# One-core attention and mixture-of-experts kernel: the pause for the experts put behind step 20 instead of 18, projections moved to the end of odd steps, first rotation inside the opening

## The chip, the cores and the metric

The kernel runs on one core of one Trainium2 chip, as a single launch. The metric is device time in microseconds (us), from one execution or as the median of several. Five instruction queues matter: TensorE (PE; its weight loads are listed apart as PEld), VectorE (DVE), ScalarE (ACT), GpSimd (POOL), and SyncE (SP), which only issues DMA. They meet at semaphores. The records show the granted TensorE clock at two levels, 1.2 and 2.4 GHz (0.50 and 1.00 in the views).

## The reference

x is 2 x 2048 tokens of width 128, in fp32. After a layer normalisation, two branches are added to x: local attention (16 heads of width 8, chunks of 64 tokens, rotated queries and keys, no causal mask) and a mixture of 8 experts of hidden width 512, of which each token takes its two best.

```
xn = layernorm(x)
q, k, v = split(xn @ w_attn.T);  q, k = rope(q), rope(k)       # per chunk of 64, 16 heads
y = softmax(q @ k.T / sqrt(8)) @ v;  attn = y @ w_proj.T
logits = xn @ gate_w + gate_b;  topv, topi = top_k(logits, 2);  we = softmax(topv)
moe = sum over the two experts e of we[e] * (gelu(xn @ W1[e] + b1[e]) @ W2[e] + b2[e])
out = x + attn + moe
```

## The kernel before

The 4096 tokens make 32 tiles of 128. Everything is written out by hand: each engine has its own instruction stream, in program order, with explicit semaphore waits. `everything` sets the order in all of them. It runs **steps** n = -2 ... 35, each of four parts, through `attention(n, part, has)`; a step is a software pipeline in which tile n-1 gets its scores, n-2 its transposed probabilities, n-3 its weighted sum and n-4 its output projection.

*Opening.* DVE takes row statistics, POOL makes 1/sqrt(var), ACT normalises tiles 0 to 27 (DVE the last four) into `xn`, PE transposes groups of four tiles and multiplies them with the gate weights. `keep_transposes` on DVE (L645) copies each group out. PE also transposes the attention weights (L411), ACT copies them (L559), and DVE spreads the rotation tables (L666). The logits are added up in L671.

*Attention.* For a **pair** of tiles, `project` (PE, L430) makes queries and keys in `qk_ps`; DVE multiplies by the tables (`sines` L826, `cosines` L830), swaps halves (`swap` L835) and adds (`turn` L844, into `rot`); ACT makes the masked keys `km` (L572). For a tile, PE makes scores in two halves (L441, the second behind the semaphore `s_half`) and the values (L461), which ACT spreads into `vbd` (L588). DVE takes the row maximum (L862) and subtracts it (L866); PE transposes (L471), ACT takes the exponential (L593), PE forms sums (L486, L492), DVE divides (L874, L884), PE projects (L499), DVE adds to `acc` (L878). In the kernel before, values and the projection of the next pair stand between the two halves of scores.

*Routing.* 34 small DVE instructions (`routing`, L698 to L809) are dealt over steps -2 to 3 by `SHARES`; after the twelfth (`both`, L720) PE counts the tokens of each expert (L418, L419). They yield `pos`, the slot of each token, and `eid`, the expert of each slot tile.

*Experts.* With `pos` known, POOL scatters the tokens into `slot_rows` in DRAM by 128-row indirect DMAs (L347, 64 of them, one behind the other). SP loads the slots back (`xs`). Behind step `EXPERTS_BEHIND` the attention pauses and `experts(k)` runs over 71 **slots** of 128 rows: PE transposes a slot (L516), DVE copies that (L907) and the weights of its expert (L893), PE multiplies (L524, hidden layer; L533, output), ACT applies gelu (L608) and scales (L615), DVE adds the bias (L915), POOL scatters the result (L368). Pairs from `LATE_PAIR` = (EXPERTS_BEHIND + 2) // 2 + 1 on are projected and rotated within this loop, one every twelve slots.

*Tail.* Then the remaining steps run, SP fetches the results of the experts, POOL adds them to `acc` in groups of tiles (L376, L379) and SP stores them.

## Time and profile before

| | us |
|---|---|
| median of 3 runs | 365.13 (364.6 to 365.6) |
| the profiled execution | 364.86 |
| its span, first to last instruction | 363.1 |
| PE busy / DVE busy / ACT busy / POOL busy in it | 308.6 / 276.1 / 202.4 / 177.0 |
| mean granted TensorE clock | 0.94 |

The span falls into an opening, the attention of the first tiles beside POOL's scatter, the expert loop, and the tail. A share of busy time over the whole span mixes these, so each stretch is read by itself.

### The profile page before, as it was taken

What the parts mean: (1) busy time and instruction counts of PE and PEld (TensorE: products, weight loads), DVE (VectorE), ACT (ScalarE), POOL (GpSimd) and SP (SyncE); (2) the same over time, 40 slices, a digit from 0 to 9 for tenths busy, and PEclk for the clock granted to TensorE, in tenths of its full rate; (3) what the DMA queues carried; (4) which work ended last, traced back from release to release, by engine and by line L of the source; (5) the groups of instructions that cost most, each with busy time, mean ns of one, the idle gap of its engine ahead of it and who ended that gap; (6) DMA issues with size and microseconds to landing.
All of it is one profiled execution on the core that took longest, in us unless ns stands there. A gap on an engine that the chain in (4) does not pass through costs nothing.

```text
span 363.1 us, 10240 instructions
## 1 busy us (share of the span) xinstructions
PE 308.6 (85%) x3808; PEld 255.2 (70%) x3808; DVE 276.1 (76%) x587; ACT 202.4 (56%) x616; POOL 177.0 (49%) x169
## 2 busy tenths in 40 slices
PE   0882479889888885999999999999999899999970
PEld 0872146556556554999999999999999666665650
DVE  6867978999999997667759677686686388888860
ACT  3832124454445443676767767767677766666430
POOL 3510007777777772166666656666566538003020
PEclk9996566999999998799999999999999999999995
DMA  8999971111111114022222222222210099102010
GB/s 230 243 222 149 334 177 47 54 53 53 46 54 54 53 54 127 23 58 64 62 78 67 61 74 61 62 67 69 68 45 31 25 248 283 54 2 60 2 47 15
DMA packets 47489, 32.48 MB, mean 89 GB/s; under 512 B 3738, under 2 KB 44221, under 8 KB 47440
## 3 DMA queue, kind: packets, MB, share of 16 engines
q1 hardware_dynamic: 43120, 23.36, 27.9%
q0 software_dynamic: 4320, 8.47, 6.7%
q8 instruction: 31, 0.51, 0.6%
q14 instruction: 18, 0.15, 0.2%
HBM read 16.47 MB, written 15.80 MB: 89 GB/s over the span
## 4 chain that ended last, share of the span: by engine, by line
PE 51%; DVE 18%; POOL 17%; issue 8%; DMA 2%; SPq 1%; POOLq 0%; DVEq 0%
PE t_ps L524 18%; PE y_ps L533 18%; POOL slot_rows L347 17%; DVE sb_mx L862 5%; PE s_ps L441 5%; DVE sb_probs L866 5%; PE m_ps L516 2%; PE qk_ps L430 2%; PE v_ps L461 2%; PE y_ps L404 1%; DMA sb_gbias<-in_L_ffn_gate_b 1%; DVE sb_stats L635 1%; PE t_ps L398 1%; DVE sb_xnT L645 1%; DMA slot_rows<-sb_xn,sb_pos 1%
## 5 line engine op out<-in xcount | busy, mean ns | idle before, releaser
L368 POOL DMA_INDIRECT token_results<-sb_ys,sb_xs x71 | 85.3, 1202 | 65.0 <-ACT sb_ys L615 51.8
L608 ACT ACTIVATE sb_hT<-t_ps,sb_wl 128x128 f32<-128x128 f32 x284 | 81.0, 368 | 43.8 <-PE t_ps L524 42.5
L347 POOL DMA_INDIRECT slot_rows<-sb_xn,sb_pos x64 | 63.2, 987 | 55.4 <-DVE sb_late L798 35.2
L524 PE MATMUL t_ps<-sb_xsT,sb_wl 128*128 128x128 f32 x568 | 76.8, 279 | 0.0
L533 PE MATMUL y_ps<-sb_wl,sb_hT 128*128 128x128 f32 x568 | 76.0, 277 | 0.5 <-DVE sb_ys L915 0.5
L524 PEld LDWEIGHTS t_ps<-sb_xsT,sb_wl 128*128 128x128 f32 x568 | 70.7, 196 | 0.4
L533 PEld LDWEIGHTS y_ps<-sb_wl,sb_hT 128*128 128x128 f32 x568 | 70.0, 194 | 0.6 <-ACT sb_hT L608 0.6
L893 DVE COPY sb_wl<-sb_expert_weights 128x1156 f32 x71 | 54.5, 767 | 20.3 <-issue 20.3
L588 ACT COPY sb_vbd<-v_ps 64x64 f32<-64x64 f32 x128 | 26.4, 206 | 50.7 <-PE v_ps L461 48.8
L441 PE MATMUL s_ps<-sb_km,sb_rot 32*64 32x256 f32 x352 | 32.0, 434 | 19.3 <-DVE sb_probs L866 13.3
L862 DVE TENSOR_REDUCE sb_mx<-s_ps 128x16 f32<-128x1024 f32 x32 | 39.0, 1220 | 10.8 <-PE s_ps L441 10.8
L593 ACT ACTIVATE sb_probsT<-t_ps 128x1024 f32<-128x1024 f32 x32 | 32.8, 1024 | 24.5 <-PE t_ps L471 24.5
L866 DVE TENSOR_TENSOR sb_probs<-s_ps,sb_mx 128x1024 f32<-128x1024 f32 x32 | 39.2, 1224 | 1.1
L471 PEld LDWEIGHTS t_ps<-sb_consts,sb_probs 128*128 128x128 f32 x256 | 28.3, 144 | 12.8 <-issue 12.7
L471 PE MATMUL t_ps<-sb_consts,sb_probs 128*128 128x128 f32 x256 | 36.0, 285 | 0.0
L915 DVE TENSOR_TENSOR sb_ys<-y_ps,sb_wl 128x128 f32<-128x128 f32 x71 | 20.7, 291 | 19.9 <-PE y_ps L533 16.9
L874 DVE RECIPROCAL sb_rsum<-y_ps 128x128 f32<-128x128 f32 x32 | 30.3, 948 | 2.8 <-PE y_ps L492 2.8
L615 ACT ACTIVATE sb_ys<-sb_ys,sb_xs 128x128 f32<-128x128 f32 x71 | 29.4, 416 | 1.1 <-DVE sb_ys L915 1.1
L441 PEld LDWEIGHTS s_ps<-sb_km,sb_rot 32*64 32x64 f32 x352 | 10.3, 139 | 27.8 <-issue 11.0
L379 POOL TENSOR_TENSOR sb_acc<-sb_acc,sb_expert_weights 128x1024 f32<-128x1024 f32 (+2 forms) x6 | 9.8, 1630 | 40.4 <-DVE sb_acc L878 40.3
L572 ACT ACTIVATE sb_km<-sb_rot,sb_consts 128x256 f32<-128x256 f32 x44 | 18.6, 497 | 18.2 <-DVE sb_rot L844 18.2
L516 PE MATMUL m_ps<-sb_consts,sb_xs 128*128 128x128 f32 x71 | 19.9, 280 | 3.8 <-DMA sb_xs<-slot_rows 3.3
(99 smaller groups left out, 377.6 us busy)
## 6 DMA issues: line engine op xcount, KB each, us to landing
slot_rows<-sb_zeros SPq DMA_DIRECT2D x1, 4680.0 KB, 28.9
sb_xs<-slot_rows SPq DMA_DIRECT2D x36, 130.0 KB, 2.3
sb_expert_weights<-in_L_ffn_w SPq DMA_DIRECT2D x1, 2048.0 KB, 33.1
sb_expert_weights<-in_L_ffn_w SPq DMA_DIRECT2D x8, 256.0 KB, 6.3
sb_xn<-token_results SPq DMA_DIRECT2D x3, 512.0 KB, 6.7
sb_expert_weights<-token_results SPq DMA_DIRECT2D x3, 512.0 KB, 8.4
out<-sb_acc SPq DMA_DIRECT2D x3, 512.0 KB, 4.3
sb_acc<-in_L_attn_x SPq DMA_DIRECT2D x3, 384.0 KB, 5.6
```

The lines of the kernel that those rows point to most:

```text
L347: pool.indirect_dma_start(xg_dram, bass.IndirectOffsetOnAxis(ap=pos[:, k, t:t + 1], axis=0), xn[:, t, :], None).then_inc(scattered[h], 16)
L368: pool.indirect_dma_start(y_dram, bass.IndirectOffsetOnAxis(ap=xs[:, u, ICOL:ROW].bitcast(I32), axis=0), ys[:, w, :], None, bounds_check=T ...
L441: mm = pe.matmul(s_ps[cs, NJ * g:NJ * (g + 1), :], rot_of(m // 2)[gs, 0, ks], km[gs, m // 2 % 2, :, ks], start=True, stop=True)
L471: mm = pe.transpose(t_ps[:, s, :], pr[:, n % 2, 2 * s:2 * s + 2, :].rearrange("p h k -> p (h k)"), ident)
L524: mm = pe.matmul(t_ps[:, FC * (m % 2) + f, :], wl[:, m % RING, f * P:(f + 1) * P], xsT[:, m % 2, :], start=True, stop=True)
L533: mm = pe.matmul(y_ps[:, 2, :], hT[:, m % 2, f, :], wl[:, m % RING, W_2 + f * C:W_2 + (f + 1) * C], start=(f == 0), stop=(f == FC - 1))
L593: act.activation(pT[:, b, :, :], t_ps[:, :, :], ACT.Exp, scale=SCALE).then_inc(pT_ready, 1)
L608: ins = act.activation(hT[:, m % 2, f, :], t_ps[:, FC * (m % 2) + f, :], ACT.Gelu, bias=wl[:, m % RING, W_B1 + f:W_B1 + f + 1])
L862: dve.tensor_reduce(mx[:, :], s_ps[:, :, :], AX.X, ALU.max).then_inc(max_done, 1)
L866: dve.tensor_tensor(pr[:, (n - 1) % 2, :, :], s_ps[:, :, :], mx[:, :].rearrange("p (h a) -> p h a", a=1).to_broadcast([P, NJ * NG, CHUNK]) ...
L874: dve.reciprocal(rsum[:, :], y_ps[:, 1, :]).then_inc(rsum_done, 1)
L893: dve.tensor_copy(wl[:, m % RING:m % RING + 1, :], wall[:, bass.ds(e, 1), :]).then_inc(wl_ready, 1)
```

## The change

`EXPERTS_BEHIND` goes from 18 to 20, so that steps 19 and 20 stand ahead of the expert loop, and `LATE_PAIR` from 11 to 12. `expert_steps` puts the first slot step within step 20 (between its parts 2 and 3) and the last two behind part 0 of step 21. On PE the values of a tile now stand ahead of both halves of scores, and the projection of the next pair at the end of odd steps. The first projection and the first sines, cosines and swap stand within the opening, the attention weights are transposed behind group 3 instead of 5, and ACT does the spreading of the tables. The routing's instructions are dealt anew over the same steps. The slot transposes use a bank of `v_ps`. ACT gets two one-element activations (Gelu ahead of the loop, Exp ahead of its end). At the end of the loop the three waits of PE move to the three places that need them. The routing's table is shown by its one line.

```diff
@@ -233,10 +234,9 @@
             for n in range(-2, TILES + LAG):
                 for part in range(4):
                     attention(n, part, lambda s: 0 <= n - s < TILES)
+                    for k in expert_steps(n, part):
+                        experts(k, lambda s: 0 <= k - s < SLOT_TILES)
                 between(n)
-                if n == EXPERTS_BEHIND:
-                    for k in range(SLOT_TILES + EXPERTS_LAG):
-                        experts(k, lambda s: 0 <= k - s < SLOT_TILES)
...
@@ -382,6 +382,14 @@
...
-                if g == TILES // 4 - 3:
+                if g == 3:
                     pe.wait_ge(wraw_in, 48)
                     for s in range(4):
                         pe.transpose(s_ps[:, 2 * s:2 * s + 2, :], raw[:, s, :], ident)
                     pe.transpose(m_ps[:, 0, 0:E * FC], raw[0:E * FC, 4, :], kc[0:E * FC, K_ID:K_ID + E * FC]).then_inc(wT_done, 1)
+                if g == 6:
+                    pe.wait_ge(wT_copied, WT_COPIES)
+                    project(0)
...
             def attention(n, part, has):
-                if n == -2 and part == 0:
-                    pe.wait_ge(wT_copied, WT_COPIES)
                 if part == 0:
+                    if has(2):
+                        wait_from(pe, vbd_ready, n - 2)
+                        if n == EXPERTS_BEHIND + 1:
+                            pe.wait_ge(xsT_ready, SLOT_TILES)
+                        pe.matmul(v_ps[:, 0, :], xnT[:, (n - 2) * P:(n - 1) * P], wv[:, :], start=True, stop=True).then_inc(v_done, 1)
...
                         pe.wait_ge(km_ready, 2 * ((n - 1) // 2) + 2)
                         wait_from(pe, sub_done, n - 1)
                         scores(n - 1, (0, 2)).then_inc(s_half, 1)
-                    if n % 2 == 0 and (n + 2) // 2 < LATE_PAIR:
-                        project((n + 2) // 2)
                 if part == 1:
-                    if has(2):
-                        wait_from(pe, vbd_ready, n - 2)
-                        pe.matmul(v_ps[:, 0, :], xnT[:, (n - 2) * P:(n - 1) * P], wv[:, :], start=True, stop=True).then_inc(v_done, 1)
...
                     wait_from(pe, pT_ready, n - 2)
+                    if n == EXPERTS_BEHIND + 1:
...
                         wait_from(pe, yT_ready, n - 3)
+                        if n == EXPERTS_BEHIND + 1:
+                            pe.wait_ge(biased, SLOT_TILES)
...
+                    if n % 2 == 1 and (n + 3) // 2 < LATE_PAIR:
+                        project((n + 3) // 2)
             def experts(n, has):
                 if n == 0:
-                    pe.wait_ge(acc_done, EXPERTS_BEHIND - 3)
+                    pe.wait_ge(vbd_ready, EXPERTS_BEHIND - 1)
...
-                    pe.transpose(m_ps[:, 0, :], xs[:, n % XS_RING, 0:C], ident).then_inc(xsT_done, 1)
+                    pe.transpose(v_ps[:, 1, :], xs[:, n % XS_RING, 0:C], ident).then_inc(xsT_done, 1)
...
+            def copy_tables():
+                act.wait_ge(consts_in, 16)
+                for f in range(2):
+                    src = kc[:, K_COS + f * CHUNK:K_COS + (f + 1) * CHUNK].rearrange("p (a t) -> p a t", a=1)
+                    act.copy(table[:, f, :, :].rearrange("p s (c t) -> p (s c) t", c=4),
+                             src.to_broadcast([P, 8, CHUNK])).then_inc(table_ready, 1)
...
             for t in range(BY_DVE):
+                if t == 4:
+                    copy_tables()
+                if t == 20:
+                    copy_raw_weights()
...
+                if n == 0:
+                    act.activation(warm[:, 0:1], kc[0:1, K_ID:K_ID + 1], ACT.Gelu)
+                if n == SLOT_TILES + 1:
+                    act.activation(warm[:, 1:2], kc[0:1, K_ID:K_ID + 1], ACT.Exp)
...
-            for g in range(5, TILES // 4):
-                keep_transposes(g)
-            dve.wait_ge(consts_in, 16)
-            for f in range(2):
-                src = kc[:, K_COS + f * CHUNK:K_COS + (f + 1) * CHUNK].rearrange("p (a t) -> p a t", a=1)
-                dve.tensor_copy(table[:, f, :, :].rearrange("p s (c t) -> p (s c) t", c=4),
-                                src.to_broadcast([P, 8, CHUNK])).then_inc(table_ready, 1)
+            keep_transposes(5)
+            keep_transposes(6)
+            dve.wait_ge(table_ready, 2)
+            sines(0)
+            keep_transposes(7)
+            cosines(0)
+            swap(0)
...
-            SHARES = (8, ROUTE_BOTH - 8, 8, 6, 6, ROUTE_END)
+            SHARES = ((1, 2, 2, 1), (1, 2, 2, 1), (0, 4, 2, 2), (1, 2, 2, 1), (1, 2, 2, 1), (1, 2, 2, ROUTE_END))
...
-                    if n % 2 == 1 and (n + 1) // 2 < LATE_PAIR - 1:
+                    if n % 2 == 1 and 0 < (n + 1) // 2 < LATE_PAIR - 1:
                         swap((n + 1) // 2)
                 if part == 1:
-                    if n % 2 == 0 and (n + 2) // 2 < LATE_PAIR:
+                    if n % 2 == 0 and 0 < (n + 2) // 2 < LATE_PAIR:
                         sines((n + 2) // 2)
...
-EXPERTS_BEHIND = 18
...
 LATE_PAIR = (EXPERTS_BEHIND + 2) // 2 + 1
...
+def expert_steps(n, part):
+    if (n, part) == (EXPERTS_BEHIND, 2):
+        return range(1)
+    if (n, part) == (EXPERTS_BEHIND, 3):
+        return range(1, SLOT_TILES + 1)
+    if (n, part) == (EXPERTS_BEHIND + 1, 0):
+        return range(SLOT_TILES + 1, SLOT_TILES + EXPERTS_LAG)
+    return range(0)
```

What moved is seen in the order of the instructions. DVE at the end of the opening, from the last copies of transposes to the second instruction of the routing (sb_logits is the sum of the gate's products, rope_products are sines and cosines, sb_sw the swap), before:

```order
L645 COPY sb_xnT<-t_ps 128x512 x3
L666 COPY sb_rope_table<-sb_consts 128x512 x2
L671 TENSOR_TENSOR sb_logits<-y_ps,sb_gbias 128x256
L698 TENSOR_REDUCE sb_best<-sb_logits 128x32
L701 TENSOR_TENSOR sb_work<-sb_logits,sb_best 128x256
L826 TENSOR_TENSOR sb_rope_products<-qk_ps,sb_rope_table 128x512
```

and the same place after:

```order
L669 COPY sb_xnT<-t_ps 128x512 x2
L676 TENSOR_TENSOR sb_rope_products<-qk_ps,sb_rope_table 128x512
L669 COPY sb_xnT<-t_ps 128x512
L680 TENSOR_TENSOR sb_rope_products<-qk_ps,sb_rope_table 128x512
L685 STREAM_SHUFFLE sb_sw<-sb_rope_products 128x512
L709 TENSOR_TENSOR sb_logits<-y_ps,sb_gbias 128x256
L736 TENSOR_REDUCE sb_best<-sb_logits 128x32
```

The first pair's three instructions went ahead of the logits, and the two table copies left the engine.

PE in the attention ahead of the pause, from the output projection of an odd step (m_ps) over the scores (s_ps), the projection of a pair (qk_ps) and the values (v_ps) of the even step behind it, before:

```order
L499 MATMUL m_ps<-sb_wp,sb_yT 128x128
L441 MATMUL s_ps<-sb_km,sb_rot 64x256 x4
L430 MATMUL qk_ps<-sb_xnT,sb_wqk 128x256 x2
L461 MATMUL v_ps<-sb_wv,sb_xnT 128x128
L441 MATMUL s_ps<-sb_km,sb_rot 64x256 x4
L471 MATMUL t_ps<-sb_consts,sb_probs 128x128 x8
```

and after:

```order
L508 MATMUL m_ps<-sb_wp,sb_yT 128x128
L390 MATMUL qk_ps<-sb_xnT,sb_wqk 128x256 x2
L458 MATMUL v_ps<-sb_wv,sb_xnT 128x128
L446 MATMUL s_ps<-sb_km,sb_rot 64x256 x8
L477 MATMUL t_ps<-sb_consts,sb_probs 128x128 x8
```

Projection and values went ahead of the scores, whose two halves now follow each other.

DVE at the pause, from the last subtraction ahead of it (sb_probs) to the second slot's copy (sb_xsT), where sb_wl is an expert's weights and sb_rsum, sb_acc and sb_yT are the division and the output sum of a step's last part, before:

```order
L866 TENSOR_TENSOR sb_probs<-s_ps,sb_mx 128x1024
L874 RECIPROCAL sb_rsum<-y_ps 128x128
L878 TENSOR_TENSOR sb_acc<-sb_acc,m_ps 128x128
L884 TENSOR_TENSOR sb_yT<-y_ps,sb_rsum 128x128
L890 TENSOR_LOAD sb_eid
L890 ISA x2
L893 ISA
L893 COPY sb_wl<-sb_expert_weights 128x1156
L907 COPY sb_xsT<-m_ps 128x128
```

and after:

```order
L887 TENSOR_TENSOR sb_probs<-s_ps,sb_mx 128x1024
L911 TENSOR_LOAD sb_eid
L911 ISA x2
L914 ISA
L914 COPY sb_wl<-sb_expert_weights 128x1156
L928 COPY sb_xsT<-v_ps 128x128
L911 TENSOR_LOAD sb_eid
L911 ISA x2
L914 ISA
L914 COPY sb_wl<-sb_expert_weights 128x1156
L895 RECIPROCAL sb_rsum<-y_ps 128x128
L899 TENSOR_TENSOR sb_acc<-sb_acc,m_ps 128x128
```

The step's last three instructions went behind the second copy of weights.

## Rows read from the trace of the kernel before

**Rows 1.** Stretches: length, busy time of PE PEld DVE ACT POOL, clock, DMA, GB/s.
```profile
63.00:137.00 74.00, 63.57 (x1091) 43.02 (x1090) 67.97 (x105) 37.01 (x98) 55.99 (x61) 1.00 0.17 54
...
139.00:142.30 3.30, 0.04 (x1) 0.00 (x0) 2.45 (x5) 0.96 (x1) 0.00 (x0) 0.97 0.38 101
142.30:148.80 6.50, 5.98 (x27) 5.74 (x28) 3.56 (x8) 2.28 (x8) 0.00 (x0) 0.50 0.50 123
...
288.00:344.70 56.70, 53.66 (x989) 35.24 (x989) 47.46 (x65) 34.65 (x91) 16.39 (x9) 1.00 0.39 104
```
**Rows 2.** Timeline (start, length, engine, line, operation, [idle before <- releaser]): scatter, first slot.
```profile
54.64 1.18 POOL L347 DMA_INDIRECT slot_rows<-sb_xn,sb_pos  x1 [35.25 <-DVE sb_late L798]
...
142.35 0.45 PE L516 MATMUL m_ps<-sb_consts,sb_xs 128*128 128x128 f32 x1 [3.31 <-DMA sb_xs<-slot_rows]
```
**Rows 3.** Timeline of DVE, from the logits to the third pair's sines.
```profile
25.25 0.42 DVE L671 TENSOR_TENSOR sb_logits<-y_ps,sb_gbias 128x256 f32<-128x256 f32 x1 [0.66 <-PE y_ps L404]
...
35.71 0.43 DVE L726 COPY sb_place<-y_ps 128x256 f32<-128x256 f32 x1 [2.17 <-PE y_ps L419]
...
37.42 0.69 DVE L826 TENSOR_TENSOR sb_rope_products<-qk_ps,sb_rope_table 128x512 f32<-128x512 f32 x1 [0.56 <-PE qk_ps L430]
...
48.18 0.69 DVE L826 TENSOR_TENSOR sb_rope_products<-qk_ps,sb_rope_table 128x512 f32<-128x512 f32 x1 [1.70 <-PE qk_ps L430]
```
**Rows 4.** Timeline of DVE in the attention ahead of the pause: one pair.
```profile
62.68 1.22 DVE L862 TENSOR_REDUCE sb_mx<-s_ps 128x16 f32<-128x1024 f32 x1
...
72.09 0.69 DVE L826 TENSOR_TENSOR sb_rope_products<-qk_ps,sb_rope_table 128x512 f32<-128x512 f32 x1 [0.70 <-PE qk_ps L430]
...
73.30 1.22 DVE L862 TENSOR_REDUCE sb_mx<-s_ps 128x16 f32<-128x1024 f32 x1
```
**Rows 5.** Timeline at the pause: last subtraction, weights of slot 0, hidden layers of slots 1 and 2.
```profile
138.26 1.23 DVE L866 TENSOR_TENSOR sb_probs<-s_ps,sb_mx 128x1024 f32<-128x1024 f32 x1
...
141.51 0.76 DVE L893 COPY sb_wl<-sb_expert_weights 128x1156 f32 x1 [0.82 <-issue]
...
145.44 1.91 PE L524 MATMUL t_ps<-sb_xsT,sb_wl 128*128 128x128 f32 x8
...
149.01 1.06 PE L524 MATMUL t_ps<-sb_xsT,sb_wl 128*128 128x128 f32 x8
```
**Rows 6.** Timeline at the loop's end: hidden layers of slots 68, 69; outputs of 69, 70; maximum.
```profile
278.47 1.06 PE L524 MATMUL t_ps<-sb_xsT,sb_wl 128*128 128x128 f32 x8
...
280.36 1.06 PE L524 MATMUL t_ps<-sb_xsT,sb_wl 128*128 128x128 f32 x8
...
283.04 1.06 PE L533 MATMUL y_ps<-sb_wl,sb_hT 128*128 128x128 f32 x8
...
284.58 1.13 PE L533 MATMUL y_ps<-sb_wl,sb_hT 128*128 128x128 f32 x8 [0.47 <-DVE sb_ys L915]
...
287.98 1.22 DVE L862 TENSOR_REDUCE sb_mx<-s_ps 128x16 f32<-128x1024 f32 x1 [1.95 <-PE s_ps L441]
```
**Rows 7.** Timeline of PE and DVE in one step of the tail, and its last maximum.
```profile
295.57 0.49 PE L461 MATMUL v_ps<-sb_wv,sb_xnT 128*128 128x128 f32 x2
295.99 0.66 PE L441 MATMUL s_ps<-sb_km,sb_rot 32*64 32x256 f32 x8
...
296.72 1.23 DVE L862 TENSOR_REDUCE sb_mx<-s_ps 128x16 f32<-128x1024 f32 x1 [0.68 <-PE s_ps L441]
...
298.63 0.49 PE L499 MATMUL m_ps<-sb_wp,sb_yT 128*128 128x128 f32 x2
...
299.35 0.45 PE L441 MATMUL s_ps<-sb_km,sb_rot 32*64 32x256 f32 x4 [0.23 <-DVE sb_probs L866]
...
344.75 1.22 DVE L862 TENSOR_REDUCE sb_mx<-s_ps 128x16 f32<-128x1024 f32 x1 [0.68 <-PE s_ps L441]
```
**Rows 8.** Timeline at 1.2 GHz: both halves of a tile's scores with nothing between them.
```profile
37.31 2.35 PE L441 MATMUL s_ps<-sb_km,sb_rot 32*64 32x256 f32 x16
...
38.53 0.30 PEld L441 LDWEIGHTS s_ps<-sb_km,sb_rot 32*64 32x64 f32 x8 [0.92 <-PE s_ps L441]
```

More of the change, by code:

```diff
@@ L384, in _, with project @@
             ident = kc[:, K_ID:K_ID + P]
+            def project(pair):
+                wait_from(pe, prod_done, pair)
+                for s in range(2):
+                    mm = pe.matmul(qk2_ps[:, s, :], wqk[:, s, :], xnT[:, 2 * pair * P:2 * (pair + 1) * P], start=True, stop=True)
+                mm.then_inc(qk_done, 1)
             pe.wait_ge(consts_in, 16)
@@ L422, in route_counts @@
                     pe.wait_ge(route, ROUTE_READ)
-            def project(pair):
-                wait_from(pe, prod_done, pair)
-                for s in range(2):
-                    mm = pe.matmul(qk2_ps[:, s, :], wqk[:, s, :], xnT[:, 2 * pair * P:2 * (pair + 1) * P], start=True, stop=True)
-                mm.then_inc(qk_done, 1)
             def scores(m, groups):
@@ L549, in _, with copy_raw_weights @@
         def _(act):
+            def copy_tables():
[4 more added lines that the diff above has]
+                             src.to_broadcast([P, 8, CHUNK])).then_inc(table_ready, 1)
+            def copy_raw_weights():
+                act.wait_ge(wT_done, 1)
+                for s, to in enumerate((wqk[:, 0, :], wqk[:, 1, :], wv[:, :], wp[:, :])):
+                    act.copy(to.rearrange("p (a c) -> p a c", a=2), s_ps[:, 2 * s:2 * s + 2, :]).then_inc(wT_copied, 1)
+                act.copy(wall[:, :, W_B1:W_2], m_ps[:, 0, 0:E * FC].rearrange("p (e f) -> p e f", e=E)).then_inc(wT_copied, 1)
             for t in range(BY_DVE):
+                if t == 4:
+                    copy_tables()
+                if t == 20:
+                    copy_raw_weights()
                 act.wait_ge(mshift_ready, sum(t >= p for p in PARTS))
@@ L554, in _ @@
                                scale=rstd[:, t:t + 1]).then_inc(xn_ready, 1)
-            act.wait_ge(wT_done, 1)
-            for s, to in enumerate((wqk[:, 0, :], wqk[:, 1, :], wv[:, :], wp[:, :])):
-                act.copy(to.rearrange("p (a c) -> p a c", a=2), s_ps[:, 2 * s:2 * s + 2, :]).then_inc(wT_copied, 1)
-            act.copy(wall[:, :, W_B1:W_2], m_ps[:, 0, 0:E * FC].rearrange("p (e f) -> p e f", e=E)).then_inc(wT_copied, 1)
             def route_exp(k):
@@ L646, in keep_transposes, with sines, cosines, swap @@
                                 t_ps[:, 4 * (g % 2):4 * (g % 2) + 4, :]).then_inc(xnT_ready, 1)
+            def sines(pair):
+                dve.wait_ge(qk_done, pair + 1)
+                wait_from(dve, rot_done, pair)
+                dve.tensor_tensor(rp[:, 1, :, :], qk2_ps, table[:, 1, :, :], ALU.mult).then_inc(sines_done, 1)
+            def cosines(pair):
+                dve.tensor_tensor(rp[:, 0, :, :], qk2_ps, table[:, 0, :, :], ALU.mult).then_inc(prod_done, 1)
+            def swap(pair):
+                dve.wait_ge(sines_done, pair + 1)
+                dve.stream_shuffle(sw[:, :, :], rp[:, 1, :, :], SWAP).then_inc(sw_done, 1)
             row_stats(0)
@@ L813, in _ @@
             the_routing = routing()
-            SHARES = (8, ROUTE_BOTH - 8, 8, 6, 6, ROUTE_END)
+            SHARES = ((1, 2, 2, 1), (1, 2, 2, 1), (0, 4, 2, 2), (1, 2, 2, 1), (1, 2, 2, 1), (1, 2, 2, ROUTE_END))
             def route_some(n, part):
-                for k in range(SHARES[n + 2] * part // 4, SHARES[n + 2] * (part + 1) // 4):
+                for k in range(SHARES[n + 2][part]):
                     next(the_routing, None)
-            def sines(pair):
-                dve.wait_ge(qk_done, pair + 1)
-                wait_from(dve, rot_done, pair)
-                dve.tensor_tensor(rp[:, 1, :, :], qk2_ps, table[:, 1, :, :], ALU.mult).then_inc(sines_done, 1)
-            def cosines(pair):
-                dve.tensor_tensor(rp[:, 0, :, :], qk2_ps, table[:, 0, :, :], ALU.mult).then_inc(prod_done, 1)
-            def swap(pair):
-                dve.wait_ge(sines_done, pair + 1)
-                dve.stream_shuffle(sw[:, :, :], rp[:, 1, :, :], SWAP).then_inc(sw_done, 1)
             def turn(pair):
```

11 lines of the change are left out of this document (4 added, 7 removed).

## The prediction

> **What bounds the kernel now.** I read the stretches first, then the timeline inside each. In the attention ahead of the pause DVE is busy for 67.97 of 74.00 us, PE for 63.57 [rows 1]: a DVE stretch. It ends nearly together with POOL's scatter, which starts at 54.64; the first slot's transpose follows at 142.35, after a wait of 3.31 for its data [rows 2]. DVE had gone to the first copy of weights by 141.51 [rows 5], so here both engines end together, and gaining on one alone would be worth almost nothing. In the expert loop PE repeats every 1.89 us (278.47 to 280.36) [rows 6]; only its own work counts there. The tail repeats every 4.37: 13 periods from the maximum at 287.98 to the one at 344.75 [rows 6, 7]. In each of them DVE idles 0.68 for the second half of scores [rows 7], so the tail is a circle of DVE and PE. What follows 344.75 I leave as it is.
>
> The sum is made against the profiled execution: span 363.1, and 1.76 around it, 364.86; the median, 365.13, is 0.27 above that.
>
> **The opening and the routing.** Sines and cosines of a pair take 1.21 (72.09 to 73.30) [rows 4]; with a swap, taken at the same 0.6, the three put ahead of the logits are 1.8 us of DVE. ACT also has the weights to copy before its last eight tiles. Against that stand DVE's table copies, which leave it, and the 0.66 that it waits for the logits anyway [rows 3]. The cost ahead of the logits lies between 1.1 (1.8 less 0.66) and about 3.2 (nothing hidden, and ACT's detour on the path with 1.4, a guess of twice the 0.7 that one such DVE instruction of 128 x 512 takes [rows 3]); I take 2.1. Behind the logits the same 1.8 are gone. The waits for the projections, 0.56 and 1.70 [rows 3], go, because the projections of pairs 1 and 2 now stand at the end of odd steps, where PE is idle. The wait of 2.17 for the counts [rows 3] stays a wait of PE's, but sines and cosines of pair 1 (1.2) now stand inside it. Sum: 2.1 - 1.8 - 2.26 - 1.2 = **-3.1** by the third tile (bounds -4.2 and -2.0). The routing gains about as much, so the scatter, 64 issues one behind the other that nothing else touches, ends 3 us earlier as well.
>
> **The attention ahead of the pause.** Between the maximum of tile 3 (62.68) and that of tile 5 (73.30) lie 10.62 us [rows 4]. Of these, 0.70 is the wait for the projection; DVE instructions that don't wait overlap a little (two of them, 0.69 and about as much, take 1.21 together), so I take 0.78 away: 9.84 a pair, DVE without a pause. PE needs less: in the tail from a second half of scores to the output projection 2.64 (295.99 to 298.63), values 0.42 (295.57 to 295.99) [rows 7], 0.75 between the halves (below), about 0.25 from projection to values, which is half the length of its 0.49; 4.06 a step, two of them and a projection of 0.9 (below) make 9.0. Seven pairs give -5.5. The subtraction of tile 17 thus goes from 138.26 [rows 5] to 129.7, and tile 19's, one pair later, starts at 139.5 and ends at 140.8. Steps 19 and 20 cost no time on the path: they fill what the earlier opening (3.1) and the waits (5.5 and 0.8) set free. The copy of the first weights follows 0.8 later [rows 5], at 141.6, against 141.51. The slots' data come at about 139.3, which covers the scatter by two microseconds.
>
> **The start of the loop.** DVE now copies two sets of weights before it does the step's last three instructions, 1.2 us together, and only then the second slot. By that the second slot's hidden layer comes at 145.5; before, it came at 145.44, because PE ran at the low clock [rows 5]. The clock was granted at 0.97 while PE stood idle from 139.0 to 142.3, at 0.50 from 142.3 to 148.8, and at 1.00 after that [rows 1]. PE still waits here, for data and then for DVE, so I take the low level again: the third slot at about 149.2 against 149.01, **+0.2**. Were the clock to stay up, it would come at 147.3, -1.7. The page "TensorE: Matmul & The Clock Gate" of the Trainium skill, Part 1, says that the engine falls to the lower level by idling; by that the shorter gaps here speak for the faster end, and the sum would be 1.9 lower.
>
> **The loop.** From the third slot at 149.01 to slot 69 at 280.36 lie 131.35 us, 67 slots of 1.89 are 126.6 [rows 5, 6]: the five late projections cost 4.7, 0.9 each. There are four now: **-0.9**.
>
> **The hand-over to the tail.** Before, the last slot's output starts at 284.58, and the maximum at 287.98 [rows 6]. Now values and the first half of scores stand between the outputs of slots 69 (283.04) and 70 [rows 6]. Eight matmuls there take 0.9 to the next start, values 0.42, the scores 0.59 (1.01 from a first half to a second one, less 0.42 for the values): output 70 at 284.95, second half at 285.85, maximum 0.73 later (295.99 to 296.72) [rows 7], at 286.6: **-1.4** (bounds -0.5, if the new waits for the loop's last writes bite, and -1.7). The switch of ACT's table leaves the tail, but it stands on no path there, and takes its time from the last scalings of results, which POOL's additions don't need for many microseconds.
>
> **The tail.** Two periods fewer: **-8.7**. In the other eleven the values leave the place between the halves of scores. The circle was: maximum to first half 2.63 (296.72 to 299.35), 1.01 to the second half, 0.73 to the next maximum; 4.37 [rows 7]. Without the values the halves follow after what the first one takes, since the second waits for it: at the low clock the second half's weights load 1.22 after the first's start, with 0.92 of waiting [rows 8]; at the high one I take the 0.66 of a half [rows 7] and 0.09 for the semaphore: 0.75. That makes 2.63 + 0.75 + 0.73 = 4.11, a little above PE's 4.06, so -0.26 a period, **-2.9** in eleven. Bounds: 0 (PE can't take the values ahead of the scores without delaying them) and -3.9 (no semaphore delay: 0.35 each).
>
> **Sum.** 0.2 - 0.9 - 1.4 - 8.7 - 2.9 = -13.7: span 349.4, execution 351.2; with the 0.27 of the median **351.4 us**.
>
> **The rivals.** *The pause comes late.* The waits of a pair don't go, because projection and values now stand ahead of the scores and make these late instead: then pairs stay at 10.62, eight of them give 6.2 more, and the time is 357.6. For it: PE's step is only 0.8 shorter than DVE's. Against it: the even step's scores have 1.2 of sines and cosines to hide behind. Chance 0.13.
>
> *The tail doesn't shorten a period.* PE's order costs what the scores gain; 2.9 more, 354.3. For it: the wait for the subtraction is only 0.23 now [rows 7], so PE is nearly full (53.66 of 56.70 [rows 1]). Chance 0.17.
>
> *The halves overlap.* The halves lie on different rows of the array (groups 0 and 2, then 1 and 3). If the second one's weights were loaded beside the first one's matmuls, it would start 0.30 behind the first, the length of the loading [rows 8]; 2.63 + 0.30 + 0.73 is 3.66, and DVE alone would bound the tail at 3.69 (4.37 less 0.68 [rows 7]), 0.42 under my 4.11 and 4.6 in eleven periods: 346.8. Against it stands the wait of 0.92 at the same place [rows 8]. The page "TensorE: Matmul & The Clock Gate" of the Trainium skill, Part 3, has this as its rule: weights load beside running matmuls where the row groups differ; the trace doesn't agree here, where a semaphore stands between. With the clock alone staying up the time is 349.5, which my case includes. Chance 0.05.
>
> *Slower.* PE's clock stays at the low level through the attention ahead of the pause. A step's PE work, 4.06, becomes 8.1 against DVE's 4.92: 3.2 lost a step. From the fifth such step on the 13.7 are gone, and seventeen would cost 54. It decides in steps 3 to 5, where the clock rose before. For it: PE was at 0.50 after its gap at the pause [rows 1]. Against it: the stretch ran at 1.00 with PE busy for 63.57 of 74.00 [rows 1], and the same work now stands denser. Chance 0.04.
>
> **How the numbers follow.** The forecast, 349 to 353.5, gets 0.61; with the tail as it was 0.17, the late pause 0.13, the overlap 0.05, slower 0.04. The range, **347 to 357.5**, takes in the bounds of the start (-1.9), the opening (1.1 either way) and the tail (2.9), and nearly all of the late pause; what it leaves out is some 0.12. About 0.3% is what a measurement can tell from no change: faster 0.94, within it 0.02 (four slow steps, or several costs at their worst ends), slower 0.04.
>
> **What would show it.** Steps right: DVE's wait before the sines gone and pairs at 9.8; the first copy of weights at 141 to 142 with tile 19 subtracted; four projections in the loop; eleven periods of 4.1 in the tail. Wrong: pairs still above 10.3, a new wait of the maximum for scores in even steps, or a granted clock of 0.5 beyond 62 us.

## The result, and the profile after

The changed kernel takes **346.71 us** (median, 346.63 to 347.58) beside 364.89 for the kernel before on the same chip: ratio 0.9505, 95% interval 0.9483 to 0.9526. The forecast was 351.4 with a range from 347.0, so the time lies 4.7 below the one and just under the other. The profiled execution has a span of 344.9 and a mean granted clock of 0.952; before it was 363.1, so the spans differ by 18.2. The time can be cut at the places that the prediction used:

| piece | before | after | difference | forecast |
|---|---|---|---|---|
| start to the third slot's hidden layer | 149.01 | 144.72 | -4.29 | +0.2 |
| from there to the output of slot 69 | 134.03 | 133.17 | -0.86 | -0.9 |
| from there to the first maximum of the tail | 4.94 | 3.61 | -1.33 | -1.4 |
| to the last maximum (13 periods, 11 periods) | 56.77 | 45.06 | -11.71 | -11.6 |
| behind it | 18.35 | 18.34 | 0.0 | 0 |
| sum | 363.1 | 344.9 | -18.2 | -13.7 |

Four of the five rows came out within about 0.1. All that is missing lies in the first one, and what stands behind it is the matter of the experiments.

The stretches of the kernel after, in the columns of [rows 1] (length, busy time of PE, PEld, DVE, ACT, POOL, granted clock, DMA share, GB/s):

```profile
60.00:136.00 76.00, 69.15 (x1212) 46.86 (x1200) 74.76 (x118) 41.12 (x112) 56.62 (x62) 1.00 0.17 53
136.00:140.00 4.00, 2.62 (x66) 1.86 (x58) 3.96 (x5) 2.51 (x3) 0.00 (x0) 1.00 0.62 146
140.00:150.00 10.00, 9.06 (x81) 8.74 (x78) 8.68 (x22) 5.55 (x20) 1.23 (x2) 1.00 0.22 56
290.00:330.00 40.00, 39.20 (x750) 26.38 (x748) 35.98 (x50) 24.37 (x66) 16.64 (x9) 1.00 0.50 132
```

The first line answers to the first of [rows 1]: DVE is busy for 74.76 of 76, where it was 67.97 of 74. The second and third answer to the two lines at the pause: the clock is 1.00 in both, where it was 0.97 and then 0.50. The last line is the tail, in which PE is now full.

The opening and the first tiles, timeline of DVE and of POOL's first scatter, beside [rows 2 to 4]:

```profile
24.52 0.69 DVE L676 TENSOR_TENSOR sb_rope_products<-qk_ps,sb_rope_table 128x512 f32<-128x512 f32 x1 [1.14 <-PE qk_ps L390]
...
27.13 0.42 DVE L709 TENSOR_TENSOR sb_logits<-y_ps,sb_gbias 128x256 f32<-128x256 f32 x1
...
35.96 0.42 DVE L764 COPY sb_place<-y_ps 128x256 f32<-128x256 f32 x1 [1.06 <-PE y_ps L431]
...
51.38 1.18 POOL L347 DMA_INDIRECT slot_rows<-sb_xn,sb_pos  x1 [31.49 <-DVE sb_late L836]
...
58.49 1.23 DVE L883 TENSOR_REDUCE sb_mx<-s_ps 128x16 f32<-128x1024 f32 x1
```

The logits come 1.88 later than before (25.25), and the maximum of tile 3 stands 4.19 earlier (62.68). The projections' waits of 0.56, 1.70 and 0.70 [rows 3, 4] are gone. From the maximum of tile 3 to that of tile 19 (137.07) eight pairs take 78.58, 9.82 each.

The pause, timeline of PE and DVE, beside [rows 5]:

```profile
138.32 1.23 DVE L887 TENSOR_TENSOR sb_probs<-s_ps,sb_mx 128x1024 f32<-128x1024 f32 x1
...
138.70 0.30 PE L528 MATMUL v_ps<-sb_consts,sb_xs 128*128 128x128 f32 x1 [1.38 <-DMA sb_xs<-slot_rows]
138.93 0.65 PE L495 MATMUL y_ps<-sb_probsT,sb_vbd 128*32 128x64 f32 x32
...
139.46 0.76 DVE L914 COPY sb_wl<-sb_expert_weights 128x1156 f32 x1
...
139.95 0.49 PE L508 MATMUL m_ps<-sb_wp,sb_yT 128*128 128x128 f32 x2
...
140.69 1.12 PE L536 MATMUL t_ps<-sb_xsT,sb_wl 128*128 128x128 f32 x8
...
142.63 0.30 PE L528 MATMUL v_ps<-sb_consts,sb_xs 128*128 128x128 f32 x1 [0.82 <-DVE sb_xsT L928]
...
142.76 1.12 PE L536 MATMUL t_ps<-sb_xsT,sb_wl 128*128 128x128 f32 x8
...
144.72 1.06 PE L536 MATMUL t_ps<-sb_xsT,sb_wl 128*128 128x128 f32 x8
```

Eight matmuls of a hidden layer take 1.12 and 1.06 here. In [rows 5] the second slot's took 1.91, the same work at 1.2 GHz. PE's idle times are 1.38 and 0.82, where one of 3.31 stood [rows 2]. The sums and the output projection of step 20 (138.93 to 140.44) stand between the first slot's transpose and its hidden layer. The first copy of weights follows the subtraction with no idle time.

The end of the loop (outputs of slots 69 and 70, first maximum of the tail), beside [rows 6]:

```profile
277.89 1.06 PE L545 MATMUL y_ps<-sb_wl,sb_hT 128*128 128x128 f32 x8
...
279.69 1.16 PE L545 MATMUL y_ps<-sb_wl,sb_hT 128*128 128x128 f32 x8
...
281.50 1.23 DVE L883 TENSOR_REDUCE sb_mx<-s_ps 128x16 f32<-128x1024 f32 x1 [0.33 <-PE s_ps L446]
```

And one period of the tail with its last maximum, beside [rows 7] (PEld is the weight load):

```profile
285.60 1.23 DVE L883 TENSOR_REDUCE sb_mx<-s_ps 128x16 f32<-128x1024 f32 x1 [0.41 <-PE s_ps L446]
...
287.83 0.39 PE L458 MATMUL v_ps<-sb_wv,sb_xnT 128*128 128x128 f32 x2
...
288.23 1.40 PE L446 MATMUL s_ps<-sb_km,sb_rot 32*64 32x256 f32 x16
...
288.96 0.21 PEld L446 LDWEIGHTS s_ps<-sb_km,sb_rot 32*64 32x64 f32 x8 [0.53 <-PE s_ps L446]
...
289.69 1.23 DVE L883 TENSOR_REDUCE sb_mx<-s_ps 128x16 f32<-128x1024 f32 x1 [0.41 <-PE s_ps L446]
...
326.56 1.22 DVE L883 TENSOR_REDUCE sb_mx<-s_ps 128x16 f32<-128x1024 f32 x1 [0.41 <-PE s_ps L446]
```

Both halves of the scores now stand in one group of 16. The second half's weights begin 0.76 after the first half's (288.20 to 288.96, 0.75 in the forecast), DVE's wait fell from 0.68 to 0.41, and the period is 45.06 / 11 = 4.10.

### The profile page after: what moved, and what is told of

It is laid out like the page before. It is cut to its first block, busy times and chain, and to the rows that moved or that the text cites. A ratio compares the mean times of both kernels' runs of the same rounds, so it can differ in the third digit from the quotient of the medians.

```text
span 344.9 us, 10243 instructions
## 1 busy us (share of the span) xinstructions
PE 302.0 (88%) x3808; PEld 249.7 (72%) x3808; DVE 274.6 (80%) x585; ACT 202.5 (59%) x620; POOL 177.0 (51%) x169
## 4 chain that ended last, share of the span: by engine, by line
PE 70%; DVE 19%; issue 5%; DMA 1%; ACT 1%; DVEq 0%; POOL 0%; SPq 0%; POOLq 0%
PE y_ps L545 18%; PE t_ps L536 18%; PE s_ps L446 9%; PE t_ps L477 6%; PE y_ps L495 4%; DVE sb_mx L883 4%; DVE sb_probs L887 3%; PE y_ps L501 3%; DVE sb_rsum L895 3%; PE m_ps L508 3%; PE v_ps L528 2%; DVE sb_rope_products L680 2%; PE qk_ps L390 2%; PE y_ps L412 2%; DVE sb_rope_products L676 2%
## 5 line engine op out<-in xcount | busy, mean ns | idle before, releaser
L347 POOL DMA_INDIRECT slot_rows<-sb_xn,sb_pos x64 | 62.2, 972 | 51.6 <-DVE sb_late L836 31.5
L536 PE MATMUL t_ps<-sb_xsT,sb_wl 128*128 128x128 f32 x568 | 75.1, 275 | 0.0
L545 PE MATMUL y_ps<-sb_wl,sb_hT 128*128 128x128 f32 x568 | 75.1, 275 | 0.0
L545 PEld LDWEIGHTS y_ps<-sb_wl,sb_hT 128*128 128x128 f32 x568 | 69.1, 192 | 0.4 <-issue 0.4
L536 PEld LDWEIGHTS t_ps<-sb_xsT,sb_wl 128*128 128x128 f32 x568 | 69.0, 192 | 0.3
L446 PE MATMUL s_ps<-sb_km,sb_rot 32*64 32x256 f32 x384 | 34.5, 430 | 11.9 <-DVE sb_probs L887 9.3
L477 PE MATMUL t_ps<-sb_consts,sb_probs 128*128 128x128 f32 x256 | 36.7, 289 | 0.0
L446 PEld LDWEIGHTS s_ps<-sb_km,sb_rot 32*64 32x64 f32 x384 | 11.1, 138 | 28.0 <-issue 14.3
L592 ACT ACTIVATE sb_km<-sb_rot,sb_consts 128x256 f32<-128x256 f32 x48 | 20.3, 496 | 16.7 <-DVE sb_rot L867 16.7
L495 PE MATMUL y_ps<-sb_probsT,sb_vbd 128*32 128x64 f32 x1024 | 21.4, 225 | 1.3 <-DVE sb_yT L905 1.3
```

The costliest lines, as they stand in the source:

```text
L347: pool.indirect_dma_start(xg_dram, bass.IndirectOffsetOnAxis(ap=pos[:, k, t:t + 1], axis=0), xn[:, t, :], None).then_inc(scattered[h], 16)
L446: mm = pe.matmul(s_ps[cs, NJ * g:NJ * (g + 1), :], rot_of(m // 2)[gs, 0, ks], km[gs, m // 2 % 2, :, ks], start=True, stop=True)
L477: mm = pe.transpose(t_ps[:, s, :], pr[:, n % 2, 2 * s:2 * s + 2, :].rearrange("p h k -> p (h k)"), ident)
L495: pe.matmul(y_ps[GRP * g:GRP * (g + 1), 0, cs], vbd_a[:, first:first + GRP], pT[:, a, 2 * g + i, cs], start=(i == 0), stop=(i == 1))
L536: mm = pe.matmul(t_ps[:, FC * (m % 2) + f, :], wl[:, m % RING, f * P:(f + 1) * P], xsT[:, m % 2, :], start=True, stop=True)
L545: mm = pe.matmul(y_ps[:, 2, :], hT[:, m % 2, f, :], wl[:, m % RING, W_2 + f * C:W_2 + (f + 1) * C], start=(f == 0), stop=(f == FC - 1))
```

## The experiments

Ratios are against the kernel before on the same chip. Executions of one opening differ among themselves: in nine kernels with the same instructions up to the logits these came between 26.50 and 28.84. So the start of the loop is told below by a distance that this leaves out: from the last subtraction ahead of the pause (tile 17's or tile 19's) to the third slot's hidden layer. It is **10.75** before (138.26 to 149.01) and **6.40** after (138.32 to 144.72).

**1. The changed kernel once more.** No edit.

> The changed kernel itself, for comparison on this chip: 346.7.

346.79, ratio 0.9508 (0.948 to 0.9536); the distance is 6.40 again (138.31 to 144.71).

**2. PE kept busy at the pause of the kernel before.** It tells whether the low clock there came from PE's idle time.

```diff
                 if n == 0:
+                    pe.wait_ge(prod_done, LATE_PAIR)
+                    for _ in range(15):
+                        pe.matmul(qk_ps[:, 0, :], kc[:, K_TRI:K_TRI + P], xnT[:, 0:P], start=True, stop=True)
                     pe.wait_ge(acc_done, EXPERTS_BEHIND - 3)
```

> The kernel before, with 15 matmuls into an unused bank put on PE where it stood idle ahead of the first slot (139.0 to 142.3); their result is overwritten. Theory (the low TensorE clock sets the start of the loop): the clock stays at 1.00, the third slot's hidden layer comes at about 146.7 instead of 149.0, the time falls by 2.2 us to about 362.7. Rival (DVE's copies set the start): third slot within 0.4 us of 149.0, time unchanged.

363.16, ratio 0.9943 (0.9923 to 0.9963). The same two stretches as in [rows 1]:

```profile
139.00:142.30 3.30, 2.86 (x26) 2.67 (x24) 1.92 (x4) 0.43 (x1) 0.40 (x1) 1.00 0.18 46
142.30:148.80 6.50, 5.09 (x41) 4.78 (x42) 4.67 (x12) 2.54 (x9) 0.00 (x0) 1.00 0.59 151
```

With PE busy for 2.86 of 3.30 instead of 0.04 the clock stayed at 1.00 instead of falling to 0.50, and the third slot came at 147.45 instead of 149.01, the distance being 9.72 (137.73 to 147.45). The time's gain, 2.0, is close to the expected 2.2; the third slot's, 1.56, is under the expected 2.3, and the distance gained only 1.03. The slots' data came later in this execution (143.08 against 142.35), which can hide a part of it.

**3. The first slot step put behind all of step 20**, so that the step's last matmuls and DVE instructions stand ahead of it, as before the change.

```diff
-    if (n, part) == (EXPERTS_BEHIND, 2):
-        return range(1)
     if (n, part) == (EXPERTS_BEHIND, 3):
-        return range(1, SLOT_TILES + 1)
+        return range(SLOT_TILES + 1)
```

> The changed kernel, with the first slot step behind the last part of step 20 on all engines instead of between its parts 2 and 3. Theory (the interleaving hides the reading of the expert's number behind the long subtraction, and keeps PE's gaps short): DVE idles 0.8 again ahead of the first copy, PE idles over 3 us and its clock falls to 0.50, the third slot comes 2.5 to 4 us later, time 349.2 to 350.7. Rival (only the order of three short instructions): at most 0.7 later, 347.4.

351.59, ratio 0.9622 (0.9587 to 0.9657): 0.9 above the expected interval, about what this execution's tile 19 came late by (139.41 against 138.32). Timeline at the pause and the stretch behind it:

```profile
142.66 0.76 DVE L914 COPY sb_wl<-sb_expert_weights 128x1156 f32 x1 [0.83 <-issue]
...
143.77 0.45 PE L528 MATMUL v_ps<-sb_consts,sb_xs 128*128 128x128 f32 x1 [3.81 <-DVE sb_xsT L928]
144.01 1.93 PE L536 MATMUL t_ps<-sb_xsT,sb_wl 128*128 128x128 f32 x8
```

```profile
143.60:150.00 6.40, 6.23 (x31) 6.26 (x32) 3.68 (x10) 2.29 (x8) 0.00 (x0) 0.52 0.00 0
```

The 0.83 ahead of the copy is back, PE idles for 3.81, the clock falls, and the distance is 10.17 (139.41 to 149.58): nearly all of what the change had won here is lost by the place of this one step.

**4. The same with PE kept busy**, to part the clock from the order. In a first try the 16 multiplications stood behind the second slot's transpose.

```diff
+                if n == 1:
+                    pe.wait_ge(prod_done, LATE_PAIR)
+                    for _ in range(16):
+                        pe.matmul(qk2_ps[:, 0, 0:P], kc[:, K_TRI:K_TRI + P], xnT[:, 0:P], start=True, stop=True)
                 if has(1):
                     m = n - 1
                     pe.wait_ge(xsT_ready, n)
```

> The changed kernel with the first slot step behind all of step 20 (as in the run that put it late), and 16 multiplications whose results nobody reads on PE ahead of the first hidden layer, where PE was idle for 3.81 us. It tells apart how much of that run's 4.8 us was the clock and how much was DVE's order. Theory: the clock stays at 1.00 from 142 to 149, the first hidden layer stays at 144.0, since DVE's copies set it, and the third comes at 147.8 instead of 149.6; the time is 349.8 instead of 351.6. What is left, 3.0 us above the changed kernel, is DVE's order (and an attention that ran 1.1 later there). Rival: the order alone makes it, the third hidden layer stays at 149.6 and the time at 351.6.

355.46, ratio 0.9727 (0.9694 to 0.976). It answered another question than was asked: the transpose itself waits for DVE, so the 3.81 stayed ahead of it and the multiplications ran in the path, at the low clock.

```profile
144.99 0.45 PE L528 MATMUL v_ps<-sb_consts,sb_xs 128*128 128x128 f32 x1 [3.81 <-DVE sb_xsT L933]
145.22 6.39 PE L533 MATMUL qk_ps<-sb_xnT,sb_consts 128*128 128x128 f32 x32
```

In the second try the same lines stand ahead of the transpose (ahead of `if has(0)`).

> As the run before it with 16 multiplications, but these stand ahead of the second slot's transpose, where PE is idle for 3.81 us; there they stood behind it, so that the idle stretch stayed. Theory: the clock is 1.00 through the first slots; counted from the subtraction of tile 19, the first hidden layer comes after 4.6 us as in the run with the late slot step, the third after 8.0 to 8.3 instead of 10.17 (6.40 in the changed kernel); the time is 349.3 to 349.9 instead of 351.6. So of the 3.8 us that the late slot step costs behind that subtraction, about 2 are the clock and 1.8 the order on DVE. Rival: the order alone makes it, the third comes after 10.2 and the time stays at 351.6.

348.14, ratio 0.9541 (0.9508 to 0.9574). The fill took 3.74 here instead of 6.39:

```profile
140.22 3.74 PE L527 MATMUL qk_ps<-sb_xnT,sb_consts 128*128 128x128 f32 x32
144.19 0.30 PE L533 MATMUL v_ps<-sb_consts,sb_xs 128*128 128x128 f32 x1 [0.23 <-DVE sb_xsT L933]
144.33 1.12 PE L541 MATMUL t_ps<-sb_xsT,sb_wl 128*128 128x128 f32 x8
...
147.78 1.06 PE L541 MATMUL t_ps<-sb_xsT,sb_wl 128*128 128x128 f32 x8
```

```profile
143.50:150.00 6.50, 6.04 (x52) 5.68 (x51) 5.64 (x15) 3.30 (x13) 0.00 (x0) 1.00 0.03 6
```

The distance is 7.95 (139.83 to 147.78). So of the 3.77 between 6.40 and 10.17, **2.2 are the clock**, and 1.55 are left for the order: the three short instructions and the idle 0.82 stand ahead of the first copy here too. The median is 1.2 under the expected interval, the distance just under the expected 8.0 to 8.3. The ratio lies 0.0081, or 3.0 us, under that of experiment 3, with half-widths of 0.0035 and 0.0033: wide enough for the 2.2.

**5. The second slot step, too, between parts 2 and 3 of step 20**, a version that might beat both.

```diff
     if (n, part) == (EXPERTS_BEHIND, 2):
-        return range(1)
+        return range(2)
     if (n, part) == (EXPERTS_BEHIND, 3):
-        return range(1, SLOT_TILES + 1)
+        return range(2, SLOT_TILES + 1)
```

> The changed kernel with the second slot step, too, between parts 2 and 3 of step 20: DVE copies the second slot ahead of the step's last three instructions (0.95, 0.23 and 0.28 us). Theory: what sets the start of the loop is DVE's row of copies, so the second hidden layer comes about 1 us earlier (141.7 instead of 142.76), the third by up to that, and the time is 345.8 to 346.3, 0.5 to 1.0 below the changed kernel. Rival: the third slot's hidden layer waits for the division and the sum that now stand behind, or for the rotation's swap, and nothing is gained: 346.7.

350.62, ratio 0.9617 (0.9588 to 0.9645): worse, where 0.5 to 1.0 less was expected, and the rival (nothing gained) fell as well.

```profile
139.86 0.30 PE L528 MATMUL v_ps<-sb_consts,sb_xs 128*128 128x128 f32 x1 [1.14 <-DMA sb_xs<-slot_rows]
141.96 0.30 PE L528 MATMUL v_ps<-sb_consts,sb_xs 128*128 128x128 f32 x1 [1.79 <-DVE sb_xsT L928]
...
143.35 1.08 PE L495 MATMUL y_ps<-sb_probsT,sb_vbd 128*32 128x64 f32 x32
...
145.35 0.96 DVE L895 RECIPROCAL sb_rsum<-y_ps 128x128 f32<-128x128 f32 x1 [0.89 <-PE y_ps L501]
```

```profile
142.00:146.00 4.00, 4.00 (x59) 3.00 (x59) 2.76 (x6) 1.14 (x4) 0.00 (x0) 0.63 0.25 67
```

In the changed kernel the sums of step 20 fill PE between the first slot's transpose and its hidden layer. Here they stand behind, PE idles for 1.14 and 1.79 with one transpose between, the granted clock is 0.63 in the next four microseconds, the sums take 1.08 instead of 0.65, and DVE waits for them with the third slot's copy queued behind: distance 9.05 (139.72 to 148.77). That is 2.65 of the 3.9 by which the time is longer; tile 19 came 1.4 later in this execution. How much of the 2.65 is the clock no run parts.

**6. The first rotation, the tables and the transposing of the attention weights as before the change**, all else changed.

```diff
-                if g == 6:
-                    pe.wait_ge(wT_copied, WT_COPIES)
-                    project(0)
...
+                if n == -2 and part == 0:
+                    pe.wait_ge(wT_copied, WT_COPIES)
+                    project(0)
...
-            sines(0)
-            keep_transposes(7)
-            cosines(0)
-            swap(0)
```

> The changed kernel, with the opening as before: weights transposed behind group 5, tables spread by DVE, the first pair's projection, sines, cosines and swap behind the logits; the projections at the ends of odd steps and the routing's new dealing stay. Theory (the opening's part moves work past the logits, and what gains are the projections' waits): within 0.7 us of the changed kernel, 346 to 347.4. Rival (the opening is what brought the attention forward): the 4.2 us by which tile 3 is earlier come back, 351.

347.35, ratio 0.9502 (0.947 to 0.9534): no difference from the changed kernel. The logits came at 25.31, the maximum of tile 3 at 59.19 (58.49 after), the scatter's start at 51.18 (51.38), the distance is 6.41. What goes ahead of the logits is what is saved behind them.

**7. The projection between the halves of scores in even steps again**, all else changed.

```diff
+                    if n % 2 == 0 and 0 < (n + 2) // 2 < LATE_PAIR:
+                        project((n + 2) // 2)
...
-                    if n % 2 == 1 and (n + 3) // 2 < LATE_PAIR:
-                        project((n + 3) // 2)
```

> The changed kernel, with the projection of a pair back between the halves of scores of even steps (from the second pair on). Theory (the projection's place removes a DVE wait of 0.7 to 0.8 a pair, and the waits of the opening): pairs of 10.6 instead of 9.82, the pause 7 to 10 us later, time 354 to 357. Rival (the values' new place does it): no change, 346.7.

358.84, ratio 0.9811 (0.9774 to 0.9848), 1.8 above the expected interval. Timeline of DVE:

```profile
57.98 1.20 DVE L883 TENSOR_REDUCE sb_mx<-s_ps 128x16 f32<-128x1024 f32 x1
...
63.86 0.69 DVE L676 TENSOR_TENSOR sb_rope_products<-qk_ps,sb_rope_table 128x512 f32<-128x512 f32 x1 [2.23 <-PE qk_ps L390]
...
65.06 1.22 DVE L883 TENSOR_REDUCE sb_mx<-s_ps 128x16 f32<-128x1024 f32 x1
```

The maximum of tile 3 comes at 65.06 instead of 58.49, and that of tile 19 at 149.99: eight pairs of 10.62 instead of 9.82. The place of one projection is worth 6.6 by tile 3 and 6.4 in the pairs. From 57 to 65 the granted clock is 0.50 in this run and 1.00 in the changed kernel, so a part of the 6.6 is the clock's.

**8. The kernel before with EXPERTS_BEHIND = 20 alone.**

```diff
-EXPERTS_BEHIND = 18
+EXPERTS_BEHIND = 20
```

> The kernel before, with nothing but EXPERTS_BEHIND = 20. Theory (steps ahead of the pause are free only where the attention has been shortened): DVE comes to the pause 10.6 later, which eats the 8.7 of the tail and the 0.9 of a late projection: about 365.5 to 367, perhaps 2 less if PE's clock stays up. Rival (there was room already): 9.6 less, 355.

364.62, ratio 0.9993 (0.9971 to 1.0015), 0.9 below the expected interval and 9.6 above the rival. The copy of the first weights:

```profile
151.52 0.76 DVE L893 COPY sb_wl<-sb_expert_weights 128x1156 f32 x1 [0.83 <-issue]
```

10.01 later than at [rows 5]: a pair of 10.6 put ahead costs what two periods of the tail and a late projection give back.

**9. The changed kernel with EXPERTS_BEHIND = 18.**

```diff
-EXPERTS_BEHIND = 20
+EXPERTS_BEHIND = 18
```

> The changed kernel, with EXPERTS_BEHIND = 18. Theory (the scatter bounds the pause, steps 19 and 20 are free beside it): two tail periods of 4.10 and a projection of 0.9 come back, the loop starts at most 1 us earlier since the slots' data come at 138.7 either way, and PE's clock falls in the longer gap: 355 to 358. Rival (steps 19 and 20 are paid on the path): 4.9 each come back at the pause, 346.

356.14, ratio 0.9748 (0.9705 to 0.979). The first slot's transpose:

```profile
138.20 0.45 PE L528 MATMUL v_ps<-sb_consts,sb_xs 128*128 128x128 f32 x1 [11.33 <-DMA sb_xs<-slot_rows]
```

Without steps 19 and 20 PE waits 11.33 for the scatter, and the first hidden layer starts at 141.25, no earlier than with them (140.69). So the later pause is worth 8.9 here (0.0243 of the ratio) and nothing in the kernel before (experiment 8): the faster attention makes the room that it fills.

**10. The kernel before with the values ahead of both halves of scores.**

```diff
                 if part == 0:
+                    if has(2):
+                        wait_from(pe, vbd_ready, n - 2)
+                        pe.matmul(v_ps[:, 0, :], xnT[:, (n - 2) * P:(n - 1) * P], wv[:, :], start=True, stop=True).then_inc(v_done, 1)
                     if has(1):
...
                 if part == 1:
-                    if has(2):
-                        wait_from(pe, vbd_ready, n - 2)
-                        pe.matmul(v_ps[:, 0, :], xnT[:, (n - 2) * P:(n - 1) * P], wv[:, :], start=True, stop=True).then_inc(v_done, 1)
```

> The kernel before, with the values' matmul alone put ahead of both halves of scores. Theory (circle of DVE and PE in the tail): each of 13 periods falls from 4.37 to 4.10, 3.5 us in all, 361.4. Rival (PE's order is full): periods of 4.37, time unchanged.

361.4, ratio 0.9891 (0.986 to 0.9922). The first, second and last maximum of the tail:

```profile
288.30 1.23 DVE L862 TENSOR_REDUCE sb_mx<-s_ps 128x16 f32<-128x1024 f32 x1 [2.12 <-PE s_ps L441]
...
292.39 1.22 DVE L862 TENSOR_REDUCE sb_mx<-s_ps 128x16 f32<-128x1024 f32 x1 [0.41 <-PE s_ps L441]
...
341.56 1.22 DVE L862 TENSOR_REDUCE sb_mx<-s_ps 128x16 f32<-128x1024 f32 x1 [0.41 <-PE s_ps L441]
```

53.26 in 13 periods, 4.10 each: this move alone makes the shorter period. The pairs ahead of the pause stay at 10.63 (63.76 to 138.15, seven of them), so the values' place is not what shortened those.

**11. The changed kernel without ACT's two one-element activations.**

```diff
-                if n == 0:
-                    act.activation(warm[:, 0:1], kc[0:1, K_ID:K_ID + 1], ACT.Gelu)
-                if n == SLOT_TILES + 1:
-                    act.activation(warm[:, 1:2], kc[0:1, K_ID:K_ID + 1], ACT.Exp)
```

> The changed kernel without ACT's two one-element activations. Theory: ACT's load of its table (1.28 us) then stands ahead of the first gelu, beside DVE's copies and PE's hidden layer, and ahead of the tail's first exponential; the first lies up to 1 us on the path of the first slots, the second on none; the time is within 0.3 of the changed kernel, at most 1.2 above it. Rival: both stand on the path, 2.6 above: 349.3.

347.57, ratio 0.9527 (0.9502 to 0.9551), the same within the openings (its logits came at 28.35); the distance is 6.41. ACT's timeline:

```profile
139.33 1.02 ACT L613 ACTIVATE sb_probsT<-t_ps 128x1024 f32<-128x1024 f32 x1 [1.64 <-PE t_ps L477]
140.38 1.28 ACT L628 ACT_TABLE_LOAD   x1
143.83 1.14 ACT L628 ACTIVATE sb_hT<-t_ps,sb_wl 128x128 f32<-128x128 f32 x4 [2.17 <-PE t_ps L536]
```

The table's load runs right behind the last exponential, ahead of the gelu's wait for PE. The written-out activation only does early what happens early without it.

## Why the prediction was right or wrong

**What missed: the start of the loop.** The prediction put the third slot at about 149.2, +0.2 against before; it came at 144.72. That is all of the 4.5 by which the sum (-13.7 against -18.2) was short, in three pieces. The last two are measured from one instruction at the pause to another, and the distance that holds them is 6.40 or 6.41 in all five traces that keep the new order there (the changed one and experiments 1, 6, 7 and 11); the first one depends on the execution.

- *Tile 19's subtraction, 1.2.* Forecast to start at 139.5, it started at 138.32. The pairs were right (9.84 against 9.82); the opening was not: -4.19 by tile 3, where -3.1 was taken. The sum had the waits of 0.56 and 1.70 of [rows 3] in it, but not a third one of the same kind ahead of tile 3, 0.80 at 61.47 in the trace of before, whose like in the next pair is the 0.70 of [rows 4]:

```profile
61.47 0.69 DVE L826 TENSOR_TENSOR sb_rope_products<-qk_ps,sb_rope_table 128x512 f32<-128x512 f32 x1 [0.80 <-PE qk_ps L430]
```

That this wait makes the piece is a reading of two traces, not shown: in eight kernels with the new opening and attention tile 3's maximum came between 57.82 and 60.77, in experiments 2 and 8, with the old ones, at 62.17 and 62.05. The opening's gain thus varies by more than the 1.2, on both sides of the forecast 3.1. Experiment 7 shows that the projections' place is what the opening lives on, experiment 6 that the rotation's is worth nothing.

- *From the subtraction to the first copy of weights, 1.0.* I carried the idle 0.82 of [rows 5] over. In it DVE's queue has, by the order of its instructions, only the fetch of the expert's number (the TENSOR_LOAD and three ISA ahead of the copy). In [rows 5] three short instructions (0.95, 0.23 and 0.28) stand between the subtraction and that fetch, and the 0.82 is idle; now the copy stands directly behind 1.23 us of subtraction, and no idle time is left. Experiment 3 brought back both, the three instructions and the 0.83. That the subtraction covers the fetch is the reading that fits these rows; no run took the fetch alone.
- *From that copy to the third slot, 2.3.* The forecast went from 141.6 to 149.2, the trace from 139.46 to 144.72. I chose the low clock because PE would still wait, for data and then for DVE. It does wait, for 1.38 and 0.82, and the clock stayed at 1.00. The prediction's own price of this choice was 1.9 (149.2 against 147.3), and experiment 4 measures 2.2 in the order with the late slot step; the 0.1 to 0.4 left of the 2.3 stay unexplained.

So the mechanism that failed is the one about the clock, and the one about the fetch; the prediction named the first as its faster end (-1.7 instead of +0.2) and put 349.5 on it, but took the other. With the clock right the forecast would still have lain 2.8 above the measured time.

The Trainium skill's page "TensorE: Matmul & The Clock Gate", Part 1, has the engine fall to the lower level by idling, and that pointed the right way. The traces agree: idle stretches of 3.31 [rows 2] and 3.81 brought 0.50 and 0.52, those of 1.38 and 0.82 nothing, and two of 1.14 and 1.79, with one transpose between them, 0.63. The waits of 11.33 in experiment 9 and 3.59 in experiment 10 also brought the low level: 0.50 from 138.2 to 142, and 0.74 over 143.5 to 150. What sets the pair of 1.14 and 1.79 apart from that of 1.38 and 0.82 no run here shows.

**The attention ahead of the pause.** DVE without a pause, 9.84 a pair: 9.82 measured, and experiment 7 gives 10.62 back with the one projection moved. That steps 19 and 20 cost no time on the path is shown by experiment 9, where the loop starts no earlier without them; experiment 8 shows that they need the faster attention for it. The rival of the late pause (357.6) did not happen; from the maximum of tile 3 to the pause DVE waits for nothing.

**The loop and the hand-over.** -0.86 and -1.33 measured for -0.9 and -1.4. The one projection fewer in the loop was priced by what five had cost, and the hand-over by its own few matmuls. Within the hand-over two small misses nearly cancel: output 70 came 1.80 after output 69, for 1.91, and the maximum 1.81 behind that, for 1.63.

**The tail.** 4.11 a period forecast, 4.10 measured, -11.71 in all for -11.6; experiment 10 shows the cause alone, so the rival of a tail no shorter fell. The rival of overlapping halves fell too: the second half's weights wait 0.53 for the first half (the row at 288.96), as they had waited 0.92 at the lower clock [rows 8]. Its time, 346.8, is next to the measured one by chance only. The Trainium skill's page "TensorE: Matmul & The Clock Gate", Part 3, has weights load beside running matmuls of another row group. The rows neither bear this out nor speak against it, though the prediction read them so: the kernel's own semaphore `s_half` holds the second half, weights and all, until the first has ended.

**Slower.** The clock did not fall in the attention: 1.00 from 60 to 136. With PE busy for 69.15 of 76.00 it had less idle time than before.

**ACT's warm activations** were left without a price, as standing on no path. That holds, and experiment 11 says why.
